# Graph attention after a layer norm: two graphs in a step instead of one

### Which function is being tuned?

```python
h = jnp.maximum(_layernorm(x, axis=-1), 0.0)
q = _heads(h @ Wq + bq); k = _heads(h @ Wk + bk); v = _heads(h @ Wv + bv)
scores = jnp.einsum('bhqd,bhkd->bhqk', q, k) / np.sqrt(HEAD_SIZE)
bias = jnp.where(graph_mask, 0.0, NEG)[:, None]
probs = jax.nn.softmax(scores + bias, axis=-1)
ctx = jnp.einsum('bhqk,bhkd->bhqd', probs, v)
ctx = ctx.transpose(0, 2, 1, 3).reshape(h.shape)
out = x + ctx @ Wf + bf
```

### What was edited?

A step now handles two graphs, a = 2p and b = 2p + 1. TensorE makes the scores of both, then the contexts of the preceding pair, v of both, three tiles, the transpositions of h of the pair four steps ahead, those of the probabilities of both, and the outputs of the preceding pair. The transposed probabilities of a graph take the banks in which its scores were, two for each of the two graphs of a step. Its context shares a bank with a transposed h. The leads are counted in pairs, the masks have four places and the scores in SBUF two. The other engines take the graphs in pairs as well.

```diff
@@ -34,12 +34,10 @@
 P = 128
 RING = 8
 GROUP = 4
-LEAD_M = 11
-LEAD_N = 9
-LEAD_H = 8
-LEAD_V = 1
-LEAD_X = 4
-LEAD_C = 2
+PAIRS = RING // 2
+LEAD_M = 5
+LEAD_H = 4
+LEAD_X = 2
 NORM_EPS = 1e-5
 MASKED = 9000000000000000.0
...
@@ -56,17 +54,15 @@
-    SHARE = [[0], [1, 2], [3, 4], [5]]
-    START, FIRST = -LEAD_M, GROUP
-    LOOPS = (B - LEAD_M - FIRST) // RING
-    SPLIT_AT = (START + 5, START + 6, START + 7, START + 10)
-    AFTER, END = FIRST + RING * LOOPS, B + LEAD_C
+    START, FIRST = -LEAD_M, GROUP // 2
+    LOOPS = (B // 2 - LEAD_M - FIRST) // PAIRS
+    SPLIT_AT = (-3, -3, -2, -1)
+    AFTER, END = FIRST + PAIRS * LOOPS, B // 2 + 1
...
@@ -118,11 +114,10 @@
-        ps_sc = [psum(f"ps_sc{i}", [P, 512]) for i in range(2)]
-        ps_pT = psum("ps_pT", [P, 2, 512])
-        ps_ctx = psum("ps_ctx", [P, 512])
-        ps_hT = psum("ps_hT", [P, 512])
+        ps_s = [psum(f"ps_s{i}", [P, 2, 512]) for i in range(2)]
+        ps_c = [psum(f"ps_c{i}", [P, 512]) for i in range(2)]
...
@@ -195,72 +190,68 @@
...
+        USES = [("v", 0), ("v", 1), ("tile", 0), ("tile", 1), ("tile", 2), ("out", 0), ("out", 1)]
+
+        def bank(p, use):
+
+            return ps_mm[(p * len(USES) + USES.index(use)) % 2]
+
...
@@ -375,11 +366,14 @@
-            def step(it, s):
-                normalise(it, s)
-                make_mask(it, s + 2)
-                add_bf(it, s + LEAD_X)
-                norm_factors(it, s + LEAD_M)
+            def step(it, p):
+                for s in pair(p):
+                    normalise(it, s)
+                    make_mask(it, s + 2)
+                for s in pair(p + LEAD_X):
+                    add_bf(it, s)
+                for s in pair(p + LEAD_M):
+                    norm_factors(it, s)
...
@@ -404,45 +398,52 @@
...
-            def step(it, s):
-                exps(it, s)
-                drain_qk(it, s)
-                hT_to_hi(it, s + LEAD_H)
-                drain_pT(it, s - 1)
-                layer_norm(it, s + LEAD_N)
-                if isinstance(it, int) and s in SPLIT_AT:
-
-                    i = SPLIT_AT.index(s)
-                    act.wait_ge(w_loaded[i], 16)
-                    act.activation(w_hi[:, i, :, :], w_raw[:, i, :, :], ACT.Copy).then_inc(w_hi_ready, 1)
+            def step(it, p):
+                a, b = pair(p)
+                exps(it, a)
+                exps(it, b)
+                drain_qk(it, p, 0)
+                layer_norm(it, a + 2 * LEAD_H)
+                drain_qk(it, p, 1)
+                layer_norm(it, b + 2 * LEAD_H)
+                drain_qk(it, p, 2)
+                hT_to_hi(it, a + 2 * LEAD_H)
+                hT_to_hi(it, b + 2 * LEAD_H)
+                drain_pT(it, a)
+                drain_pT(it, b)
+                if isinstance(it, int):
+                    for i in range(4):
+                        if SPLIT_AT[i] == p:
+                            act.wait_ge(w_loaded[i], 16)
+                            act.activation(w_hi[:, i, :, :], w_raw[:, i, :, :], ACT.Copy).then_inc(w_hi_ready, 1)
             run(act, step)
...
@@ -466,12 +467,12 @@
                 g = s // GROUP
                 if s % GROUP == 0:
                     wait(pe, qk_drained, it * (2 * TILES) + (g + 1) * TILES)
-                wait(pe, masked, count(it, s, NH))
+                wait(pe, pT_drained, count(it, s, plus=-1))
                 j = (s % GROUP) * P
                 for c in range(C):
                     for e in range(2):
                         rows = slice(e * D, e * D + D)
-                        last = pe.matmul(head_scores(2 * c + e), qk_T[rows, 0, g % 2, c, j:j + P],
+                        last = pe.matmul(head_scores(s, 2 * c + e), qk_T[rows, 0, g % 2, c, j:j + P],
                                          qk_T[rows, 1, g % 2, c, j:j + P], start=True, stop=True)
                 last.then_inc(scores_ready, 1)
...
@@ -479,11 +480,12 @@
                 if not inside(it, s):
                     return
                 wait(pe, v_drained, count(it, s, plus=1))
-                wait(pe, cT_split, count(it, s))
+                if not isinstance(it, int) or s + 2 * LEAD_H < B:
+                    wait(pe, hT_split, count(it, s + 2 * LEAD_H, plus=1))
                 wait(pe, pT_drained, count(it, s, plus=1))
                 for h in range(NH):
                     o = D * (h % 2)
-                    last = pe.matmul(ps_ctx[o:o + D, (h // 2) * P:(h // 2 + 1) * P],
+                    last = pe.matmul(ps_c[s % 2][o:o + D, (h // 2) * P:(h // 2 + 1) * P],
                                      v_rows[:, s % V_RING, h * D:(h + 1) * D], pT[:, s % 2, h, :],
                                      start=True, stop=True)
                 last.then_inc(ctx_ready, 1)
...
@@ -492,10 +494,13 @@
                 if not inside(it, s):
                     return
-                wait(pe, hT_split, count(it, s - (isinstance(it, int) and s < LEAD_H)))
+                if not isinstance(it, int) or s >= 2 * LEAD_H + 2:
+                    wait(pe, cT_split, count(it, s - 2 * LEAD_H - 2, plus=1))
+                else:
+                    wait(pe, hT_split, count(it, s, plus=-1))
                 wait(pe, h_ready, count(it, s, plus=1))
                 for c in range(C):
-                    last = pe.transpose(hT_bank(it, s)[:, c * P:(c + 1) * P], h_rows[:, s % 2, c * P:(c + 1) * P], ident[:])
+                    last = pe.transpose(ps_c[s % 2][:, c * P:(c + 1) * P], h_rows[:, s % 2, c * P:(c + 1) * P], ident[:])
                 last.then_inc(hT_ready, 1)
             def project_v(it, s):
...
@@ -530,30 +535,35 @@
...
             def transpose_probs(it, s):
                 if not inside(it, s):
                     return
-                wait(pe, pT_drained, count(it, s))
                 wait(pe, probs_ready, count(it, s, plus=1))
                 for h in range(NH):
                     c = (h % HALF) * P
-                    last = pe.transpose(ps_pT[:, h // HALF, c:c + P], probs_n[:, s % 2, h, :], ident[:])
+                    last = pe.transpose(ps_s[s % 2][:, h // HALF, c:c + P], probs_n[:, s % 2, h, :], ident[:])
                 last.then_inc(pT_ready, 1)
-            def step(it, s):
-                scores(it, s)
-                context(it, s - LEAD_C)
-                project_qk(it, s)
-                project_v(it, s + LEAD_V)
-                transpose_h(it, s + LEAD_H)
-                transpose_probs(it, s - 1)
-                project_out(it, s - LEAD_C)
+            def step(it, p):
+                for s in pair(p):
+                    scores(it, s)
+                for s in pair(p - 1):
+                    context(it, s)
+                for s in pair(p):
+                    project_v(it, s)
+                project_qk(it, p)
+                for s in pair(p + LEAD_H):
+                    transpose_h(it, s)
+                for s in pair(p):
+                    transpose_probs(it, s)
+                for s in pair(p - 1):
+                    project_out(it, s)
             run(pe, step)
...
@@ -625,26 +635,36 @@
...
-            def step(it, s):
-                if isinstance(it, int) and s + LEAD_M < GROUP:
-                    row_moments(it, s + LEAD_M)
-                mask_and_max(it, s)
-                split_context(it, s - LEAD_C)
-                drain_v(it, s + LEAD_V)
-                invert_sums(it, s)
-                hT_to_lo(it, s + LEAD_H)
-                residual(it, s - LEAD_C)
-                if not isinstance(it, int) or s + LEAD_M >= GROUP:
-                    row_moments(it, s + LEAD_M)
-                if isinstance(it, int) and s in SPLIT_AT:
-
-                    i = SPLIT_AT.index(s)
-                    dve.wait_ge(w_hi_ready, i + 1)
-                    dve.tensor_tensor(w_lo[:, i, :, :], w_raw[:, i, :, :], w_hi[:, i, :, :].bitcast(F32),
-                                      ALU.subtract).then_inc(w_lo_ready, 1)
+            def step(it, p):
+                a, b = pair(p)
+                first = isinstance(it, int) and 2 * (p + LEAD_M) < GROUP
+                if first:
+                    for s in pair(p + LEAD_M):
+                        row_moments(it, s)
+                mask_and_max(it, a)
+                mask_and_max(it, b)
+                drain_v(it, a)
+                invert_sums(it, a)
+                split_context(it, a - 2)
+                drain_v(it, b)
+                split_context(it, b - 2)
+                invert_sums(it, b)
+                if not first:
+                    for s in pair(p + LEAD_M):
+                        row_moments(it, s)
+                for s in pair(p + LEAD_H):
+                    hT_to_lo(it, s)
+                for s in pair(p - 1):
+                    residual(it, s)
+                if isinstance(it, int):
+                    for i in range(4):
+                        if SPLIT_AT[i] == p:
+                            dve.wait_ge(w_hi_ready, i + 1)
```

(130 more changed lines are left out.)

### What does the profiler show before the change?

One profiled execution on the slowest core, in us unless ns is written; L12 is line 12 of the kernel. 1 busy time (PEld: TensorE's weight loads), 2 busy tenths in 40 slices (PEclk: granted clock), 3 DMA queues, 4 the chain that ended last, 5 costly groups with the idle time before them and its releaser, 6 DMA issues.

```text
span 1198.0 us, 27935 instructions
## 1 busy us (share of the span) xinstructions
PE 1177.9 (98%) x8256; PEld 1022.0 (85%) x8256; DVE 639.9 (53%) x2692; ACT 676.9 (57%) x2118; POOL 542.0 (45%) x1287
## 2 busy tenths in 40 slices
PE   5999999999999999999999999999999999999997
PEld 4788888888888888888888888888888888888886
DVE  4555555555555555554555556455555645565444
ACT  5665555556555555565555555555555555555553
POOL 4544544454444445444544444454444444444433
PEclk9999999999999999999999999999999999999999
DMA  5111111111111111111111111111111111111001
GB/s 162 30 56 41 42 48 48 42 39 55 42 42 42 55 39 42 48 48 42 39 55 42 42 42 54 40 42 48 48 42 39 55 42 42 42 54 35 23 28 40
DMA packets 44185, 55.51 MB, mean 46 GB/s; under 512 B 5504, under 2 KB 44160, under 8 KB 44160
## 3 DMA queue, kind: packets, MB, share of 16 engines
q1 hardware_dynamic: 44160, 55.20, 14.4%
HBM read 30.02 MB, written 25.17 MB: 46 GB/s over the span
## 4 chain that ended last, share of the span: by engine, by line
PE 97%; ACT 1%; DVE 1%; issue 0%; DMA 0%; POOL 0%; DVEq 0%; POOLq 0%; ACTq 0%
PE ps_mm L459 69%; PE ps_sc L474 9%; PE ps_ctx L486 9%; PE ps_pT L546 7%; PE ps_hT L498 3%; ACT probs L407 0%; ACT h_rows L398 0%; DMA x_in<-in_x_dram 0%; ACT w_hi L445 0%; DVE neg_scores L586 0%; DVE cT_lo L597 0%; DVE cT_hi L595 0%; PE ps_ctx L498 0%; DVE w_lo L646 0%; ACT qk_T L425 0%
## 5 line engine op out<-in xcount | busy, mean ns | idle before, releaser
L374 POOL TENSOR_SCALAR probs_n<-probs,inv_sum 128x128 f32<-128x128 f32 x768 | 271.3, 377 | 582.1 <-DVE inv_sum L605 474.8
L407 ACT ACTIVATE probs<-neg_scores,neg_max 128x128 f32<-128x128 f32 x768 | 298.4, 390 | 284.0 <-DVE neg_max L586 284.0
L459 PE MATMUL ps_mm<-hT_hi,w_hi 128*128 128x512 f32 x576 | 241.0, 418 | 2.2 <-DVE hT_lo L611 2.2
L620 DVE TENSOR_TENSOR v_rows<-ps_mm,bv_rows 128x384 f32<-128x384 f32 x128 | 71.4, 558 | 307.2 <-PE ps_mm L459 307.2
L459 PE MATMUL ps_mm<-hT_lo,w_hi 128*128 128x512 f32 x576 | 229.3, 398 | 0.0
L459 PE MATMUL ps_mm<-hT_hi,w_lo 128*128 128x512 f32 x576 | 227.5, 395 | 0.0
L586 DVE CUSTOM_DVE_ANT_0 neg_scores<-ps_sc,mask 128x128 f32<-128x128 f32 x768 | 172.4, 287 | 15.4 <-issue 7.3
L425 ACT ACTIVATE qk_T<-ps_mm,bias_qk 128x512 f32<-128x512 f32 x192 | 129.7, 676 | 72.0 <-PE ps_mm L459 71.3
L628 DVE TENSOR_TENSOR out_rows<-ps_mm,x_bf 128x384 f32<-128x384 f32 x128 | 71.4, 558 | 163.2 <-PE ps_mm L459 163.2
L459 PEld LDWEIGHTS ps_mm<-hT_hi,w_hi 128*128 128x128 f32 x576 | 108.3, 188 | 43.8 <-issue 20.9
L407 ACT ACTIVATION_READ_ACCUMULATOR probs<-neg_scores,neg_max 128x1 f32 x768 | 143.9, 187 | 0.0
(11 more groups left out here) (41 smaller groups left out, 1823.2 us busy)
## 6 DMA issues: line engine op xcount, KB each, us to landing
x_in<-in_x_dram SPq DMA_DIRECT2D x128, 192.0 KB, 2.4
out_dram<-out_rows SPq DMA_DIRECT2D x128, 192.0 KB, 1.9
adj_in<-in_adj_dram SPq DMA_DIRECT2D x32, 64.0 KB, 2.0
w_raw<-in_L_gnn_Wq_dram SPq DMA_DIRECT2D x1, 576.0 KB, 6.4
w_raw<-in_L_gnn_Wk_dram SPq DMA_DIRECT2D x1, 576.0 KB, 7.8
w_raw<-in_L_gnn_Wv_dram SPq DMA_DIRECT2D x1, 576.0 KB, 6.7
w_raw<-in_L_gnn_Wf_dram SPq DMA_DIRECT2D x1, 576.0 KB, 7.4
bv_rows<-in_L_gnn_bv_dram SPq DMA_DIRECT2D x1, 192.0 KB, 5.6
```

What stands on the lines that cost most here:

```text
L374: last = pool.tensor_scalar(probs_n[:, s % 2, h, :], probs[:, s % 2, h, :], inv_sum[:, s % 2, h:h + 1], 1.0, ALU.mult, ALU.mult)
L407: last = act.activation(probs[:, s % 2, h, :], neg_scores[:, h, :], ACT.Exp, bias=neg_max[:, h:h + 1], scale=-1.0, accum_out=row_sum[:, h: ...
L459: last = pe.matmul(o, lhsT, rhs, start=(n == 0), stop=(n == 3 * C - 1))
L620: dve.tensor_tensor(v_rows[:, s % V_RING, :], bank(s - LEAD_V, ("v", 0))[:, 0:H], bv_rows[:], ALU.add).then_inc(v_drained, 1)
```

### How long did it take before?

| | us |
|---|---|
| median of 3 runs | 1200.32 (1200.12 to 1200.87) |
| the profiled execution | 1199.8 |
| its span | 1198.0 |
| TensorE busy (matmuls) | 1177.9, 98% |
| TensorE busy (weight loads, beside the matmuls) | 1022.0, 85% |
| VectorE busy | 639.9, 53% |
| ScalarE busy | 676.9, 57% |
| GpSimd busy | 542.0, 45% |
| granted clock of TensorE | 1.0 |

### What was expected?

The prediction took TensorE, busy 98% of the span, as the bound: 1200 - 19 (passages) + 6 (end) + 1 (start) = 1188, set at 1187 us because some passages may have gone uncounted; range 1178 to 1196.

### Did it help?

The edit saved 2.6% of the run time.

The changed kernel takes 1169.14 us (1168.46 to 1169.69, 4 runs) against 1200.25 us, a ratio of 0.974 (95% interval 0.9723 to 0.9756). That is 31 us less; the forecast was 1187 us with a range of 1178 to 1196, so the direction was right and the gain more than twice the size.

The account below looks back on a forecast made before the run.

Parts of the forecast that it names:

- TensorE as the bound: Whole kernel: TensorE is busy 98% of the span at full clock and waits only at the two ends.
- way to slower: Order within the pair makes TensorE wait 0.4 us in each of 64 pairs, 26 us; chance of slower 0.08.
- The 1213 us given for that case: Time forecast if TensorE waits 0.4 us in each of 64 pairs and the saving at the passages fails as well.
- the term for the middle: Mid-kernel: grouping two graphs makes each passage come once for two graphs, 0.15 us x 128 = 19 us less.
- a passage between matmuls of split operands and plain fp32 matmuls: TensorE mid-kernel: longer distances where split and plain fp32 matmuls meet, together about 0.30 us a graph.
- The 0.09 us: From transposed probabilities to the output: this passage costs about 0.09 us, counted within the 0.30 us a graph.
- 4 us of waiting in each of the last two pairs: At the end: no q and k projections fill the softmax wait; 4 us twice, less some 2 us, 6 added.
- 1 us away for two weight splits in one step: At the start: splitting two weights in one step adds about 1 us.

### Why the gain was more than twice the forecast

The forecast took TensorE as the bound and its own lost time as what can be won. That held: TensorE is busy 98% of the span in both kernels and waits only at the ends. The prediction's way to slower, a wait of 0.4 us in each pair, did not come about: between 46 and 1133 us of the span TensorE waits nowhere. (The 1213 us given for that case is the forecast plus 26 and still holds the saving; with the saving gone too it would be about 1232.)

The step that failed is the term for the middle, 19 us. The prediction took the loss to be a passage between matmuls of split operands and plain fp32 matmuls, three of them a graph at about 0.10 us, of which half is saved: 0.15 us a graph. Measured is 0.28 us a graph, 0.56 a pair of graphs (18.32 us to 17.76), 32.5 us over the 58 pairs in the middle and, by an estimate from these, 36 over all 64. It erred in the cause and so in the size:

- The main cause of the gain is that the array changes its shape half as often. Scores use 64 rows of it, contexts 64 columns, everything else all of it. Going into the scores costs 0.10 us ahead of them and 0.10 after the first two of them; from scores to contexts 0.10 and 0.05; from contexts to the projection 0.10 and 0.10: 0.55 us for each block of scores and contexts, and the change makes one block for two graphs. With only this block divided again by the projection of v, a pair took 18.27 us, so 0.51 of the 0.56 were gone (the kernel took 1203.9 us).
- More than half of this lies within what looks like one group of matmuls. The prediction compared only the distances at the edges of a group (0.27 us instead of 0.17, 0.34 instead of 0.23) and not its length with its count: 12 score matmuls take 0.87 us and 24 take 1.54, so 0.20 us of each group do not depend on the count; for the contexts it is 0.14. These 0.34 us a pair the prediction did not have.
- The type of the matmul costs next to nothing. With the transpositions of probabilities (plain fp32, the full array) and the outputs of the changed kernel taken in turn, a passage more each way, a pair took 0.02 us more. The 0.09 us that the prediction put down to the passage from transposed probabilities to the output is real at the second output matmul, but the first one follows the last transposition 0.08 us sooner than one transposition follows another; only one side had been read. And with scores and contexts of the changed kernel in turn, no such passage more but two more changes of shape, a pair took 0.31 us more and the kernel 1188.3 us.
- With scores and contexts of the changed kernel made at the full shape, the distance into the scores fell from 0.27 to 0.17 us, and the first score's weights were loaded under the matmul ahead. The block grew by 2.17 us, 0.54 less than the 2.71 that its slower matmuls alone would make. In the changed kernel the load waits: ahead of the first score TensorE's weight path stands idle for 0.25 us. The Trainium skill says in "TensorEngine Tiling (Array Packing)", section "Key Properties", that such a change empties the engine: "Changing tiling mode (not just tile) drains the TensorE". The trace agrees with it: the three changes of a block cost 0.55 us, while going within the scores from one half of 64 rows to the other costs nothing, as matmuls there start in twos, 7 ns apart, every 0.11 us.

The end came out near the forecast, in part by luck. Predicted was 4 us of waiting in each of the last two pairs, less 2 us of waits that the kernel before had there, 6 in all. The waits came, but cost less: behind the scores of graph 120 they are 7.2 us, against 3.0 in the kernel before, so 4.2 more. About 1.5 us came from a stretch at half clock, for which the prediction had no term: in the last pair but one the six transpositions of the second graph's probabilities and the first six output matmuls took 3.24 us, and the same twelve in the last pair, at full clock, 1.77. Together that is 5.7 us; the end as a whole is only 4.5 us longer, because the last four pairs save 0.56 us each as well and 1 us of work has moved there from the start. The order within the last pairs causes the waits: with an output moved between the two transpositions those for normalised probabilities fell from 6.5 to 3.3 us, no stretch at half clock followed, and the kernel took 1165.3 us.

At the start the prediction gave 1 us away for two weight splits in one step. This term had the wrong sign. The wait for the split came (3.1 us), but the first transpositions of h in pairs ran ahead sooner, so that the first tile starts at 14.28 us instead of 15.74. Up to the scores of graph 4 the start gained 3.4 us, some 1 of which is the work that moved to the end.

### What carries over to other kernels?

Where TensorE never waits, look at which part of the array each matmul uses, and count the changes: matmuls of the same shape belong together, and their type mattered little here (0.02 us a pair). Read the fixed cost of a group from its length at two counts, not from the gap at its edge, and read both sides of a passage. A batch of two also lengthens the end, where nothing fills the wait for the second graph; there an order that takes turns was better than one in groups (1165.3 us against 1169.1).

### What was not expected of the hardware?

A short wait cost twice at the end of the changed kernel. In the last pair but one TensorE waits 1.47 and 1.77 us for probabilities, and then the granted clock is at half (1.2 GHz) for about 3 us. A window of the kernel after (its stretch, its length, busy us of PE, PEld, DVE, ACT and POOL, granted clock, DMA share, GB/s):

```profile
1138.00:1141.20 3.20, 3.07 (x12) 3.07 (x13) 0.00 (x0) 0.81 (x1) 0.38 (x2) 0.50 0.00 0
```

Output matmuls follow each other every 0.32 us there (1139.79 to 1140.11) instead of 0.17. In the last pair of that execution, waits of the same length (1.50 and 1.76 us) were not followed by a lower clock. With the block of scores and contexts divided by the projection of v, both of the last two pairs were, for over 6 us each:

```profile
1168.10:1174.80 6.70, 5.07 (x19) 4.76 (x18) 0.19 (x1) 1.62 (x2) 2.19 (x7) 0.50 0.00 0
1185.10:1191.90 6.80, 5.70 (x21) 5.30 (x22) 0.23 (x2) 1.62 (x2) 2.12 (x6) 0.50 0.00 0
```

With the second wait of each pair cut to 0.2 us, by an output moved ahead of it, the clock stayed at full to the end of the work. So the longer pair of waits goes with the lower clock, but why it follows one time and not another, these runs do not show.
